# Attention sums folded to 64 rows, gates in four 64x64 tiles, and the second normalisation in groups behind the gates

**Profile.** The page is one execution under the profiler, slowest core; times in us unless marked ns, Lnnn a source line. Parts: engine busy times, 40 slices in busy tenths (PEclk is TensorE's granted clock), DMA queues, the critical chain, the costliest instruction groups (busy, mean ns, idle before and its releaser), DMA issues. The chain is left out here.

```text
span 2059.6 us, 32109 instructions
## 1 busy us (share of the span) xinstructions
PE 1778.0 (86%) x11621; PEld 646.4 (31%) x11621; DVE 1296.9 (63%) x1819; ACT 1167.4 (57%) x1553; POOL 592.3 (29%) x308
## 2 busy tenths in 40 slices
PE   5467877877765899999999999999796998999998
PEld 1011111111103444444444444444233342333333
DVE  2259999999985866666666666666265445433343
ACT  3799999999624444444444444444342655666665
POOL 0798988888522200000000000000102131222222
PEclk9899999999977999999999999999897899999999
DMA  2220220121033100000000001000201001000000
GB/s 93 88 104 32 75 76 32 52 80 52 28 126 108 35 10 6 9 10 10 9 10 10 5 10 41 10 10 10 82 1 32 1 5 41 10 7 10 7 10 9
DMA packets 22823, 69.66 MB, mean 34 GB/s; under 512 B 4912, under 2 KB 12336, under 8 KB 21296
## 3 DMA queue, kind: packets, MB, share of 16 engines
q1 hardware_dynamic: 22560, 67.07, 10.0%
q10 hardware_dynamic: 144, 0.96, 0.1%
HBM read 47.84 MB, written 13.62 MB: 30 GB/s over the span
## 5 line engine op out<-in xcount | busy, mean ns | idle before, releaser
L1024 ACT ACTIVATE at_prob<-at_ps_s 128x896 f32<-128x896 f32 x336 | 304.6, 917 | 422.2 <-PE at_ps_s L915 422.0
L1184 DVE TENSOR_REDUCE at_mpart<-at_ps_m 112x1 f32<-112x448 f32 x784 | 442.8, 620 | 154.1 <-PE at_ps_m L904 154.1
L424 DVE TENSOR_TENSOR cm_prod<-cm_ps_ev,win 128x1792 f32<-128x1792 f32 x196 | 388.3, 2018 | 13.1 <-ACT cm_ps_ev L475 9.5
L1617 ACT ACTIVATE ge_hid<-ge_ps,ffn 128x448 f32<-128x448 f32 x448 | 251.1, 634 | 160.4 <-PE ge_ps L1484 159.5
L368 POOL TENSOR_TENSOR cm_diff<-front 128x1792 f32<-128x1792 f32 x98 | 320.8, 3277 | 68.8 <-POOLq L113 38.8
L931 PE MATMUL at_ps_a<-at_prob,win 128*64 128x448 f32 x1344 | 295.9, 554 | 11.8 <-DVE attn L1166 11.8
L581 PE MATMUL cm_ps_acc<-cm_prod,cst 128*32 128x504 f32 x1568 | 218.7, 630 | 76.2 <-DVE cm_prod L424 45.9
L904 PE MATMUL at_ps_m<-front,vh 128*112 128x448 f16 x784 | 266.6, 363 | 7.8 <-DVE at_mpart L1184 5.1
L915 PE MATMUL at_ps_s<-vh,front 128*128 (+3 forms) x700 | 247.1, 353 | 1.3 <-DMA vh<-at_mrow 1.2
L915 PE MATMUL at_ps_s<-vl,front 128*128 (+3 forms) x700 | 246.7, 352 | 0.0
L1801 POOL MEMSET wt<- 128x6272 f16 x1 | 5.3, 5324 | 785.0 <-POOLq L794 785.0
(11 more groups left out here) (200 smaller groups left out, 1775.6 us busy)
## 6 DMA issues: line engine op xcount, KB each, us to landing
win<-x_dram SPq DMA_DIRECT2D x28, 868.0 KB
at_rden<-rden_dram SPq DMA_DIRECT2D x28, 224.0 KB, 3.2
x_dram<-win SPq DMA_DIRECT2D x4, 962.0 KB
conv_out<-cm_cout SPq DMA_DIRECT2D x28, 112.0 KB, 4.0
win<-x SPq DMA_DIRECT2D x2, 1568.0 KB, 12.8
t_dram<-front SPq DMA_DIRECT2D x2, 1568.0 KB, 6.8
front<-attn SPq DMA_DIRECT2D x8, 392.0 KB, 6.2
front<-t_dram SPq DMA_DIRECT2D x2, 1568.0 KB, 9.5
```

The costliest lines, as they stand in the source:

```text
L424: v.tensor_tensor(prod[:, hs, :, 0:CH].rearrange("p s (r c) -> p s r c", c=W), ev.rearrange("p s (r c) -> p s r c", c=W), wv, ALU.mult).th ...
L1024: act.activation(prob_of(s)[0:w, 0:a, :], ps_s[0:w, (s + 1 - par) % 2, 0:a, 0:CH], ACT.Exp).then_inc(exp_done, 1)
L1184: v.tensor_reduce(mpart[:, e // NCH, e % NCH:e % NCH + 1], ps_m[0:NORM, e % RB, 0:CH], AX.X, ALU.max).then_inc(rough_max, 1)
L1617: act.activation(hid[:, j % NHB, :], ps[:, hidden_bank(b, j), 0:CH], ACT.Gelu, bias=mat("b1", n, 1)).then_inc(gelu_done, 1)
```

**Starting point.**

| | us |
|---|---|
| median of 3 runs | 2061.49 |
| range of the runs | 2061.42 to 2064.23 |
| time of the profiled execution | 2061.42 |
| its span, first to last instruction | 2059.6 |
| TensorE busy | 1778.0 (86%) |
| DVE / ACT / POOL busy | 1296.9 / 1167.4 / 592.3 |
| mean granted TensorE clock | 0.961 |

**Computes.**

```
t = to_tokens(x)
# attention: n = ln(t); scores from n; attn = softmax(scores) @ n
cat = concatenate([n, attn])
z = tanh(cat @ z_w.T + z_b); r = sigmoid(cat @ r_w.T + r_b); f = sigmoid(cat @ f_w.T + f_b)
t = t + r * n + f * z
# experts: top 2 of 8 by logits
m = ln(t); logits = m @ Wg + bg
t = t + sum over the two best e of w[e] * (gelu(m @ W1[e] + b1[e]) @ W2[e] + b2[e])
```

**Change tried.** In attention, `block_out` copies the sums into a staging area with two slots (`stage`, inside `attn`). SP sends the 64 rows of one half to the other partitions (`moved_half`), one more DMA in each block. POOL adds the two halves (64 rows) and multiplies by the inverted denominator (`finish`); DVE's `multiply` is gone. Image 2t's sums end in partitions 64 to 127 and image 2t+1's in 0 to 63, both in `attn[:, 2t+1]`.

The gates are four matmuls with 64 rows and 64 columns each: two for `xhat` at tile positions (0,0) and (64,64), two for the sums at (64,0) and (0,64). The sums of a gate are written behind the inputs of the next gate and wait on `input_done` of their own gate.

`turn` multiplies by the matrix `centre`, so that means and centring go; ACT squares each group from PSUM; variance, power and scaling run by groups, two and three chunks behind the gates (TURN_D = 2), `turn_back` five and `logits` six behind (BACK_D = 5), for pair 0. `first_expert` for pair 0 stands ahead of the last chunk's residual. ACT's casts of the experts' weights move from the start to chunks 3 and 4, and POOL zeroes `wt` after its seven powers. Pair 1's work is in groups too and stands earlier in image 0's units, which use four banks from unit 5 on.

```diff
-                def multiply(m, k, n):
-                    v.wait_ge(rden_in, (n + 1) * 16)
-                    v.tensor_tensor(attn[:, m, columns_of(k)], attn[:, m, columns_of(k)], rden[:, :],
-                                    ALU.mult).then_inc(divided, 1)
...
+                def finish(m, k, n, par):
+
+                    at = attn[sum_rows(m), 2 * (m // 2) + 1, columns_of(k)]
+                    pool.wait_ge(divided, n + 2)
+                    pool.wait_ge(half_in, (n + 1) * 16)
+                    pool.tensor_tensor(at, stage[sum_rows(m), par, :], moved_half[sum_rows(m), par, :],
+                                       ALU.add).then_inc(halves_added, 1)
+                    pool.wait_ge(rden_in, (n + 1) * 16)
+                    pool.wait_ge(halves_added, n + 1)
+                    pool.tensor_tensor(at, at, rden[sum_rows(m), :], ALU.mult).then_inc(divided, 1)
...
+                def gate_input(n):
+                    (t, k), j = divmod(n // 3, NCH), n % 3
                     if n >= 4:
                         pe.wait_ge(tanh_done, n - 3)
                     for i in range(2):
-                        pe.matmul(ps[64 * i:64 * i + 64, n % 4, 0:CH], mat("wx", 2 * j + i, C), xhat[:, t, at],
-                                  start=True, stop=False, tile_position=(0, 64 * i))
+                        part = slice(64 * i, 64 * i + 64)
+                        ins = pe.matmul(ps[part, n % 4, 0:CH], mat("wx", 2 * j + i, C)[part, :],
+                                        xhat[part, t, columns_of(k)], start=True, stop=False,
+                                        tile_position=(64 * i, 64 * i))
+                    ins.then_inc(input_done, 1)
+
+                def gate_sums(n):
+
+                    (t, k), j = divmod(n // 3, NCH), n % 3
+                    pe.wait_ge(input_done, n + 1)
                     for i in range(2):
...
+                        other = slice(64 - 64 * i, 128 - 64 * i)
+                        ins = pe.matmul(ps[part, n % 4, 0:CH], wa[other, j * C:(j + 1) * C],
+                                        attn[other, 2 * t + 1, columns_of(k)], start=False, stop=True,
+                                        tile_position=(64 - 64 * i, 64 * i))
...
+                for i in range(NB):
+                    for n in range(3 * i, 3 * i + 3):
+                        gate_input(n)
+                        if n >= 1:
+                            gate_sums(n - 1)
+                    if i == NB - 1:
+                        gate_sums(3 * NB - 1)
+                    if 0 <= i - TURN_D < NG:
+                        turn(0, i - TURN_D)
+                    if 0 <= i - BACK_D < NG:
+                        turn_back(0, i - BACK_D)
+                    if i == BACK_D + 1:
+                        pe.wait_ge(ffn_in, 16)
+                    if 0 <= i - BACK_D - 1 < NG:
+                        logits(0, i - BACK_D - 1)
...
-                    if (k, j) == (5, 3):
+                    if (k, j) == (3, 11):
                         weight_exp(1)
...
-                    if (k, ep) == (4, 1):
+                    if (k, ep) == (3, 0):
                         first_expert()
-                    if (k, ep) == (4, 2):
+                    if (k, ep) == (3, 1):
                         second_expert()
-                    if (k, ep) == (5, 0):
+                    if (k, ep) == (3, 2):
                         weights(1)
```

More of the change, by code:

```diff
@@ L856, in _ @@
                                            ALU.pow).then_inc(rstd_done, 1)
+                def finish(m, k, n, par):
[7 more added lines that the diff above has]
+                    pool.tensor_tensor(at, at, rden[sum_rows(m), :], ALU.mult).then_inc(divided, 1)
+                pool.memset(mhalf[:, 0:1], -0.5).then_inc(divided, 1)
+                pool.memset(mhalf[:, 1:2], -0.5).then_inc(divided, 1)
+                for n in range(B * NCH):
+                    finish(*divmod(n, NCH), n, n % 2)
             @block.tensor
@@ L1207, in body @@
                         query_rest(b + 1, q, i + NCH, ps_m[:, PROJECT_BANK, 0:CH])
-                    if step not in ((0, 0), (0, 1)):
-                        multiply(*before(b, q, 2), i - 2)
                 steps(v, body)
-                last = (B - 1, NCH - 1, B * NCH - 1)
-                block_out(*last)
-                invert(last[2])
-                multiply(*last)
+                last = B * NCH - 1
+                block_out(last, last % 2)
+                invert(last)
 def gates_and_experts(nc, tok, ffn_c, wa, xhat, xT, attn, tres, in_t, t1_dram, out):
@@ L1242, in gates_and_experts @@
         hb = sb("ge_hb", [128, 2])
-        mean = sb("ge_mean", [128, R])
         var = sb("ge_var", [128, R])
@@ L1425, in turn_weights @@
                     ins.then_inc(w_turned, 1)
-                for k in range(NCH):
-                    for j in range(3):
-                        gate(0, k, j)
-                    if k >= 2:
-                        turn(0, k - 2)
-                for i in range(3 * NCH):
-                    gate(1, i // 3, i % 3)
-                    if i < 2:
-                        turn(0, NG - 2 + i)
-                    if BACK <= i < BACK + NG:
-                        turn_back(0, i - BACK)
-                pe.wait_ge(ffn_in, 16)
-                logits(0)
+                for i in range(NB):
[13 more added lines that the diff above has]
+                        logits(0, i - BACK_D - 1)
                 for g in range(NG):
```

263 lines of the change are left out of this document (140 added, 123 removed).

**Outcome.** The kernel now needs 1.4% less time.

| | us |
|---|---|
| before, median of 4 runs | 2061.45 (2061.03 to 2064.23) |
| after, median of 4 runs | 2033.11 (2031.57 to 2037.45) |
| ratio after to before | 0.9863, 95% interval 0.9846 to 0.9881 |
| profiled execution of after, its span | 2037.45, 2035.7 |
| forecast | 2042.6, range 2028 to 2056 |

A forecast was written before the change was run, and what follows sets the result against it. The prediction took attention and the units to be bound by TensorE, with room to win only in the gates. From 2061.42 us it summed +0.5 (attention), -23.3 (gates) and +4 (image 0's units) to 2042.6 us, range 2028 to 2056.

The forecast's parts named there:

- Attention: 0 and 0.5: Attention: no gain in the blocks, bounds -1 to +1.5 us; +0.5 us at its end from POOL's longer multiply.
- Gates: 100.7 forecast: Gates stage: 100.7 us against 124.0, so -23.3 us, bounds -34.5 and -12, with four tiles making a gate 0.75 us.
- full / half / taken: Gates, entry through loop steps: 48.4 us at TensorE's full clock, 60.8 at half clock; the middle, 54.6, taken.
- entry to first turn: Start of the gates: 12.5 us at either clock, with TensorE starting cold, two chunks and two residuals in a row.
- to the end of the turns' loop: Gates up to the last step whose turn waits for a residual, and the next: 48.4 to 60.8 us, 54.6 taken.
- four steps and last residual but one: Later gates: four steps bound by gates, ACT's copies and DVE, then to the end of chunk 12's residual, 19.5 us.
- DVE's choice, with 5 us for POOL: End of the gates: 13.0 us of bias, experts, last residual, exponential and weights, plus 5 for POOL holding DVE (0 to 7.7).
- Image 0's units: +4 forecast: Image 0's units: about 4 us slower, waits and slow clock 18 us against 14 before, bounds -4 and +10.
- Rival 1: Gates: row tiles don't overlap, a gate stays at 1.5 us, stage 106.9 us, total 2048.8 us; chance 0.12.
- rival 2: Gates: both input tiles write one PSUM bank and go in turn, 2.25 us a gate, total 2069 us; chance 0.06.
- Rival 3: Gates: half clock throughout and POOL in the way, 110.6 us, image 0's units +8, total 2056.5 us; chance 0.12.
- Rival 4: Gates: full clock and POOL yields to DVE, 89.5 us, units +1, total 2028.4 us; chance 0.12.

The follow-up runs named there:

- e3: Changed kernel with pair 1's exponential, weights, turned weights and switch to four banks later in image 0's units: 2020.0 us, those units 129.6 us.
- e4: Changed kernel with DVE's bias and first expert behind the last residual instead of ahead of it: gates stage 94.2 us, image 0's units 147.61 us.
- e8: Changed kernel with pair 1's choice later, bias and first expert behind the last residual, and unit 0 begun ahead of the turned weights: 2021.1 us.
- e7: Changed kernel with POOL forming the low half in eight operations of 392 columns instead of one of 3136: gates stage 93.36 us, image 0's units 146.38 us.
- e6: Changed kernel with turns as plain transposes, the mean not taken off: gates stage 91.26 us, image 0's units 141.67 us.
- e5: Changed kernel with inputs and sums of the gates both contracting over all 128 rows: gates stage 110.5 us, one execution 2049.8 us.
- e1: Changed kernel with only the gates' input matmuls contracting over all 128 rows, sums still over 64: gates stage 118.9 us, 2060.44 us in all.
- e2: Changed kernel with each chunk's third sum ahead of the turn, not behind the next chunk's first input: gates stage 91.0 us, 2033.6 us in all.

**Why the prediction was right, and where it was off.**

**What bounds.** Right in all: attention and the later units are TensorE's, and the gain came from the gates alone (-29.3 us, where the whole without the convolution lost 29.0). Of the 9.5 us between forecast and result 6.1 are in the gates and 3.1 in image 0's units, both on the same side.

**Attention: 0 and 0.5.** The stage differs by 0.06 us (839.38 and 839.44). TensorE's waits for the copy are the same to the digit:

```profile
PE at_ps_a L957 <- DVE attn L1193: 10.5, 23, 0.5
```

POOL's two operations took 1.13 us each, as taken from the earlier trace rows. From the start of the last matmul of the sums to the first gate it took 9.61 us before and 10.14 after: +0.5 as forecast, though the whole stage does not show it beside its scatter.

**Gates: 100.7 forecast, 94.6 measured.** The steps, in us from the first gate's input:

| | full / half / taken | measured |
|---|---|---|
| entry to first turn | 12.5 / 12.5 / 12.5 | 11.95 |
| to the end of the turns' loop | 48.4 / 60.8 / 54.6 | 48.9 |
| four steps and last residual but one | 19.5 | 19.2 |
| DVE's choice, with 5 us for POOL | 18.0 | 17.9 |
| turned weights | 8.6 | 8.6 |

Of the 6.1 us missed, 5.7 are in one choice: the middle between full and half clock for the loop. In the loop TensorE ran at full clock but for one stretch of 3.4 us that began with the first turn (idle for 1.85 us ahead of it). The argument for half clock was an idle time of 2.3 us in each step. It was 1.59, as the rows at 1506.44 show. The sums of the last gate start 0.02 us behind the first input and not in the slot after it, so the chain from input to turn is 4.35 us and not 4.63, and TensorE's last matmul of a gate ends later than its slot.

But the length of the idle time doesn't settle the clock, and the forecast could not have known better from it. In before, idle times of 2.12 and 2.23 us had been followed by half clock, and so was a shorter one, which the forecast did not look at (half clock from 1634.78 to 1638.19):

```profile
1634.64 0.46 PE L1484 MATMUL ge_ps<-attn,w1h 128*128 128x448 f16 x1 [1.62 <-ACT ge_hid L1617]
```

Against that, four of 1.59 us in a row in after, with 3.8 us or more of work between, were not, nor were 1.97 and 1.96 us ahead of the first turn in e3 and e4, or one of 2.88 us in e8. So the 48.4 us at full clock were the better term (48.9 measured), but that it came so is what the runs show, not what the rows of before say; taking the middle was a guess. The turn's own price, 1.08 us against 0.6, was missed; the shorter chain makes up for more than half of that (5.43 us a step for the 5.2 worked out).

**POOL.** The 5 us came out as 5.04 (5.62 - 0.58), all at the low half; the memset cost nothing. That the sum fits is luck: I had taken a value between 0 and 7.7, and the low half alone paid it. e4 and e7 show why it is hard to get back. The sentence of the Trainium skill, GPSIMD Engine Reference, Specifications, by which the whole 7.7 us would be paid, holds for the low half (an operation with two SBUF inputs on each side) and not for the memset.

**Image 0's units: +4 forecast, +0.9 measured.** The waits were foreseen one by one: 5 us for the exponential (5.77), 3.4 for the weights (3.77), three of 2.1 (1.59, 0.85, 2.11), 1 in unit 5 (1.03). What was off is the waste that the kernel before had, 14.0 us by subtraction, and the 18 us set against it. In it I had priced pair 1's work by rows of the gates at mixed and half clock: 7.2 us for logits, 8.6 for turned weights. Between other work at full clock the seven groups' turn-backs and logits take 8.1 us together (unit 2 against unit 1, 23.72 - 15.62), the turned weights about 3.6 (1.03 us for two groups). With 15.6 us for a narrow unit that leaves 143.5 - 109.3 - 2.7 - 8.1 - 3.6 = 19.8 us of waste in before, and 144.4 - 78.1 - 29.9 - 4.9 - 8.1 - 3.6 = 19.8 in after (4.9 and 2.7 are unit 0's turns with the half clock at its start, by the centre matrix and, by e6, without). What is left is the longer turn, 2.2 us, less 1.4 that two wide units give.

**The rivals.** Rival 1 (tiles don't overlap) and rival 2 (they collide in one bank) fall by the rows at 1506.44: both input tiles write one bank from different rows of the array, to different partitions, and start within 0.02 us with the other two. The sentence of the Trainium skill, TensorEngine Tiling (Array Packing), Restrictions and Gotchas, that different row tiles cannot access one PSUM bank at the same time shows no cost in this use, a gate taking 0.75 us. e5 is rival 1 on the chip: 110.5 us for the 106.9 given, too low by the turn's 0.48 us in seven steps. Rival 3 (half clock throughout) fell with the clock. Rival 4 (full clock, POOL yields, 2028.4) was right about the clock and wrong about POOL; the result lies between it and the forecast.

**What to carry to other kernels.**

Where a faster engine turns a stage into a chain of waits, look at what its queue holds between the chain's links: here one matmul pair behind a turn cost 0.9 us a step (1.9 us over the stage, since taking it out costs time in other steps), and a choice of experts four Gelu too early, with the steps behind it, 15 us. Before filling an idle stretch, list every chain that ends at its far end, transfers too; the one that is second by a few us is the next bound. Price work that moves by rows from the surroundings it moves to, since the same logits cost 7.2 us in a row, the clock falling at 1576.75 in the middle of them, and 5.6 between other matmuls at full clock.

**What was not expected of the hardware.**

- Changing the tile shape from pair to pair (128 rows by 64 columns, then 64 by 64) cost 0.14 us for each pair of 0.76 us (e1 against e5); with it the gates lost 24.2 us, 8.4 of them by the change of shape, and the gain of the whole change was gone.
- Four 64x64 tiles of 32-bit matmuls started within 0.02 us and ran as long as one pair, though they wrote two banks, two tiles each.
- A POOL operation with two inputs from SBUF held a DVE operation of that kind from 0.6 us to 5.0 or 5.6 us, until 0.4 us behind its own end; in eight pieces it held six of them by 0.6 to 0.8 us and itself grew from 6.1 to 9.2 us.
- With the same instructions image 0's units took 144.2 to 144.4 us in some runs and 146.4 to 147.6 in others, with 10.6 or 17.9 us of TensorE's work at half clock (after, e2). What decides between the two is open.
- The length of an idle time did not tell whether half clock followed: behind 1.62 us it did (before), behind 2.88 us it didn't (e8), and behind the same wait of 2.11 us in unit 4 it did in three runs (e2, e4, e7) and not in four (after, e1, e5, e6).
